# A two-layer transformer kernel: the first tiles of an attention update taken singly, ScalarE normalising them, VectorE's decoding step moved

## The diff under test

The first piece (tiles 0 and 1) of the update and of the front goes tile by tile: each tile has its own statistics, reciprocal root, addition, norm, turn, high part and remainder. Its norm is done by ScalarE (scale and shift; GpSimd works the shift out). The four tiles are turned into four banks. The second piece keeps its joint statistics and reciprocal root, but is normed, turned and split tile by tile. The five filler products become three, half of one, and one, with the single turns between them. On VectorE the decoding subtraction `dequant_lo(2)` stands right behind the second piece's addition, and `codes_join(EARLY)` moves from ahead of the update's statistics to behind the second tile's split. GpSimd does its shifts later. Semaphores that count pieces now count tiles (the doubled counts are left out below).

```diff
+        def turned_early(t):
+            return ps[:, (2, 3, T0, T1)[t], 0:D].rearrange("p (k c) -> p k c", k=KC)
...
-            keep_clock(5)
-            pe.wait_ge(S["u_added"], 1)
-            front(FB)
+
+            def early_turn(t):
+                pe.wait_ge(S["f_xn"], 2 * FB + t + 1)
+                for k in range(KC):
+                    last = pe.transpose(turned_early(t)[:, k, :], xn[:, t // PT, t % PT, k * P:(k + 1) * P], ident[:])
+                last.then_inc(S["f_turned"], 1)
+
+            keep_clock(3)
+            early_turn(0)
+            keep_clock(1, width=PW)
+            early_turn(1)
+            keep_clock(1)
...
-            pe.wait_ge(S["f_lo"], FB + 1)
-            mlp_pre(0, first, False, ((0, ""),))
-            pe.wait_ge(S["u_added"], 2)
-            front(FB + 1)
-            mlp_pre(0, first, False, ((1, ""),))
-            mlp_pre(1, first, False)
-            pe.wait_ge(S["f_lo"], FB + 2)
+            pe.wait_ge(S["f_lo"], 2 * (FB + 1))
+            mlp_pre(0, first, False)
+            pe.wait_ge(S["u_added"], 2 * 2)
+            early_turn(2)
+            mlp_pre(1, first, False, ((0, ""),))
+            early_turn(3)
+            mlp_pre(1, first, False, ((1, ""),))
+            pe.wait_ge(S["f_lo"], 2 * (FB + 2))
             mlp_pre(0, rest)
...
-            front(FB)
-            front(FB + 1)
+
+            def early_norm(t):
+                act.wait_ge(S["f_shift"], t + 1)
+                act.wait_ge(S["f_turned"], 2 * (FB - 1))
+                act.activation(xn[:, 0, t, :], x[:, t, :], ACT.Identity, scale=frstd[:, 0, t:t + 1],
+                               bias=fshift[:, t:t + 1]).then_inc(S["f_xn"], 1)
+
+            def early_hi(t):
+                act.wait_ge(S["f_turned"], 2 * FB + t + 1)
+                act.activation(xh[0][:, :, tokens(t)], turned_early(t), ACT.Copy).then_inc(S["f_hi"], 1)
+
+            early_norm(0)
+            early_hi(0)
+            early_norm(1)
+            early_hi(1)
+            early_hi(2)
+            early_hi(3)
...
-            codes(EARLY)
-            update_stats(UA, "u_turned", 1)
-            update_stats(UA + 1, "u_turned", 2)
-            add_and_stats(UA, FB)
+            codes_spread(EARLY)
+
+            def early_update(t):
+                dve.wait_ge(S["u_turned"], 2)
+                dve.bn_stats(ustats[:, 0, t, 0:6], update_source(UA)[:, t, :]).then_inc(S["u_stats"], 1)
+                dve.wait_ge(S["u_stats"], t + 1)
+                dve.bn_aggr(umv[:, 0, t, :], ustats[:, 0, t, :]).then_inc(S["u_mv"], 1)
+
+            def early_add(t):
+                dve.wait_ge(S["u_rstd"], t + 1)
+                dve.scalar_tensor_tensor(x[:, t, :], update_source(UA)[:, t, :], urstd[:, 0, t:t + 1], x[:, t, :],
+                                         ALU.mult, ALU.add).then_inc(S["u_added"], 1)
+
+            def early_stats(t):
+                dve.wait_ge(S["u_added"], t + 1)
+                dve.wait_ge(S["f_mv"], 2 * FB)
+                dve.wait_ge(S["f_xn"], 2 * (FB - 1))
+                dve.bn_stats(fstats[:, 0, t, 0:6], x[:, t, :]).then_inc(S["f_stats"], 1)
+                dve.wait_ge(S["f_stats"], 2 * FB + t + 1)
+                dve.bn_aggr(fmv[:, 0, t, :], fstats[:, 0, t, :]).then_inc(S["f_mv"], 1)
+
+            def early_lo(t):
+                dve.wait_ge(S["f_hi"], 2 * FB + t + 1)
+                dve.tensor_tensor(xl[0][:, :, tokens(t)], turned_early(t), xh[0][:, :, tokens(t)].bitcast(F32),
+                                  ALU.subtract).then_inc(S["f_lo"], 1)
+
+            def later_norm(t):
+                dve.wait_ge(S["f_rstd"], 2 * (FB + 2))
+                dve.wait_ge(S["f_turned"], 2 * FB)
+                dve.tensor_scalar(xn[:, 1, t - PT, :], x[:, t, :], fmv[:, 1, t - PT, 0:1], frstd[:, 1, t - PT:t - PT + 1],
+                                  ALU.subtract, ALU.mult).then_inc(S["f_xn"], 1)
+
+            early_update(0)
+            early_update(1)
+            update_stats(UA + 1, "u_turned", 4)
+            early_add(0)
+            early_stats(0)
+            early_add(1)
+            early_stats(1)
             update_add(UA + 1)
-            front_norm(FB)
-            dve.wait_ge(S["u_added"], UA + 2)
+            dequant_lo(2)
+            early_lo(0)
+            dve.wait_ge(S["u_added"], 2 * (UA + 2))
             front_stats(FB + 1)
-            front_lo(FB)
-            front_norm(FB + 1)
-            dequant_lo(2)
-            front_lo(FB + 1)
-            update_stats(UA + 2, "u_turned", 3)
-            update_stats(UA + 3, "u_turned", 4)
+            early_lo(1)
+            codes_join(EARLY)
+            later_norm(2)
+            later_norm(3)
+            early_lo(2)
+            early_lo(3)
+            update_stats(UA + 2, "u_turned", 6)
+            update_stats(UA + 3, "u_turned", 8)
...
-            updates(UA)
-            front(FB)
+            def early_update_rstd(t):
+                pool.wait_ge(S["u_mv"], t + 1)
+                pool.tensor_tensor(urstd[:, 0, t:t + 1], umv[:, 0, t, 1:2], neghalf[:, 0:1], ALU.pow) \
+                    .then_inc(S["u_rstd"], 1)
+
+            def early_rstd(t):
+                pool.wait_ge(S["f_mv"], 2 * FB + t + 1)
+                pool.wait_ge(S["f_xn"], 2 * (FB - 1))
+                pool.tensor_tensor(frstd[:, 0, t:t + 1], fmv[:, 0, t, 1:2], neghalf[:, 0:1], ALU.pow) \
+                    .then_inc(S["f_rstd"], 1)
+                pool.wait_ge(S["f_rstd"], 2 * FB + t + 1)
+                pool.tensor_scalar(fshift[:, t:t + 1], fmv[:, 0, t, 0:1], frstd[:, 0, t:t + 1], -1.0,
+                                   ALU.mult, ALU.mult).then_inc(S["f_shift"], 1)
+
+            early_update_rstd(0)
+            early_update_rstd(1)
+            update_rstd(UA + 1)
+            early_rstd(0)
+            early_rstd(1)
             front(FB + 1)
+            update_shift(UA)
+            update_shift(UA + 1)
```

More of the change, by code:

```diff
@@ L90, in build_program @@
         frstd, top = place("frstd", [P, 2, PT], F32, top)
+        fshift, top = place("fshift", [P, PT], F32, top)
         ustats, top = place("ustats", [P, 2, PT, 9], F32, top)
@@ L265, in build_program @@
                  "idle_ready half_ready wa_hi wa_lo "
-                 "eps_ready f_stats f_mv f_rstd f_xn f_turned f_hi f_lo "
+                 "eps_ready f_stats f_mv f_rstd f_shift f_xn f_turned f_hi f_lo "
                  "u_turned u_stats u_mv u_rstd u_shift u_off u_added g_stats g_mv g_rstd g_added g_shift g_off h_stats h_mv h_rstd h_xn h_turned h_hi h_lo x_shifted end_stats end_mv end_rstd end_mean end_centred end_added "
@@ L383, in front @@
             def front(F):
-                pe.wait_ge(S["f_xn"], F + 1)
-                turn_piece(T0 + F % 2, xn[:, F % 2]).then_inc(S["f_turned"], 1)
+                pe.wait_ge(S["f_xn"], 2 * (F + 1))
+                turn_piece(T0 + F % 2, xn[:, F % 2]).then_inc(S["f_turned"], 2)
             def attention_turn(U):
@@ L396, in attention_turn @@
                         last = pe.transpose(update_source(UA + U)[:, t, k * P:(k + 1) * P], qT[:, k, at:at + P], ident[:])
-                last.then_inc(S["u_turned"], 1)
+                last.then_inc(S["u_turned"], 2)
             pe.wait_ge(S["idle_ready"], 1)
@@ L426, in _ @@
                     if n == 0:
-                        pe.wait_ge(S["f_lo"], 2 * g + 1)
+                        pe.wait_ge(S["f_lo"], 2 * (2 * g + 1))
                         project(g, i, m, bank, first)
-                        pe.wait_ge(S["f_lo"], 2 * g + 2)
+                        pe.wait_ge(S["f_lo"], 2 * (2 * g + 2))
                         project(g, i, m, bank, rest).then_inc(S["proj"], 1)
@@ L434, in _ @@
                     if g == 0 and n == 3:
-                        pe.wait_ge(S["f_lo"], 2)
+                        pe.wait_ge(S["f_lo"], 2 * 2)
                         front(2)
@@ L441, in _ @@
             keep_clock(1)
-            pe.wait_ge(S["f_lo"], 4)
+            pe.wait_ge(S["f_lo"], 2 * 4)
             for U in range(2 * NG):
                 attention_turn(U)
-            keep_clock(5)
-            pe.wait_ge(S["u_added"], 1)
-            front(FB)
+            def early_turn(t):
[8 more added lines that the diff above has]
+            keep_clock(1)
             def mlp_pre(n, w=slice(0, GW), done=True, halves=((0, "pre_ready"), (1, "up_ready"))):
@@ L485, in _ @@
                 if n + 2 == FC:
-                    pe.wait_ge(S["f_lo"], FB + 4)
+                    pe.wait_ge(S["f_lo"], 2 * (FB + 4))
                 if n + 2 < NG * FC:
@@ L491, in _ @@
                 if n == 0:
-                    pe.wait_ge(S["u_added"], 4)
+                    pe.wait_ge(S["u_added"], 2 * 4)
                 if n == FC:
@@ L575, in _ @@
             pe.wait_ge(S["wc_lo"], 2)
-            pe.wait_ge(S["f_lo"], FCC + 2)
+            pe.wait_ge(S["f_lo"], 2 * (FCC + 2))
             kv(0)
@@ L579, in _ @@
             q_projection(0)
-            pe.wait_ge(S["u_added"], UB + 3)
```

(73 more changed lines are left out.)

## The computation

```python
x = x + _layernorm(_L0_attn_ref(_layernorm(x), W, b))      # the change acts on this sum ...
x = x + _layernorm(_L0_ffn_ref(_layernorm(x), ...))        # ... and on the inner norm here
x = x + _layernorm(_L1_attn_ref(_layernorm(x), Wq, Wk, Wv, Wu, Wo))
x = x + _layernorm(_L1_ffn_ref(_layernorm(x), ...))        # top 2 of 8 experts

def _L0_attn_ref(x, W, b):
    q, k, v = split(x @ W + b, 3)
    qn = q / norm(q, axis=1); kn = k / norm(k, axis=1)
    return qn * sum(kn * v, axis=1)                         # q times one factor per column

def _L0_ffn_ref(x, ...):                                    # weights in packed 4-bit codes
    return (gelu(x @ Wg.T) * (x @ Wu.T)) @ Wd.T             # 256 -> 2048 -> 256
```

## Baseline

| | |
|---|---|
| Time, median of 3 runs | 261.94 us (261.04 to 289.08) |
| Time of the profiled execution | 262.26 us |
| Span of its slowest core (core 0) | 260.3 us |
| Spans of cores 0 to 7 | 260.3, 257.6, 259.2, 257.8, 258.6, 258.6, 258.0, 258.6 us |
| Mean granted TensorE clock, core 0; the others | 0.993; 0.997 to 1.000 |
| TensorE busy | 246.3 us, 95% of the span |
| VectorE, ScalarE, GpSimd busy | 180.4, 126.2, 94.0 us |
| The chain that ended last | TensorE 82%, VectorE 7%, ScalarE 4% |

### Profiler output for the unedited kernel

One profiled execution on the slowest core, in us unless ns is written; L12 is line 12 of the kernel. 1 busy time (PEld: TensorE's weight loads), 2 busy tenths in 40 slices (PEclk: granted clock), 3 DMA queues, 4 the chain that ended last, 5 costly groups with the idle time before them and its releaser, 6 DMA issues.

```text
span 260.3 us, 4117 instructions; the slowest of 8 cores (257.6 to 260.3 us)
## 1 busy us (share of the span) xinstructions
PE 246.3 (95%) x1467; PEld 211.9 (81%) x1467; DVE 180.4 (69%) x410; ACT 126.2 (48%) x236; POOL 94.0 (36%) x121
## 2 busy tenths in 40 slices
PE   7999798999999999999998999999999979999993
PEld 5888448888888888888887888889888648999993
DVE  4889877988989955517796342447974686557765
ACT  2689903475464543333514244553434463566323
POOL 3167445776867650004391001801300241610003
PEclk9999989999999999999999999999999999999999
DMA  5963300132231014000000039000000000000002
GB/s 140 234 191 97 121 0 5 60 119 92 93 86 37 3 20 182 3 0 0 3 0 0 0 109 350 8 3 0 0 0 3 0 0 4 0 0 0 3 3 81
DMA packets 8387, 13.32 MB, mean 51 GB/s; under 512 B 1408, under 2 KB 7456, under 8 KB 8112
## 3 DMA queue, kind: packets, MB, share of 16 engines
q1 hardware_dynamic: 8368, 13.06, 16.4%
HBM read 12.53 MB, written 0.52 MB: 50 GB/s over the span
## 4 chain that ended last, share of the span: by engine, by line
PE 82%; DVE 7%; ACT 4%; issue 4%; DMA 1%; POOL 0%; SPq 0%; DVEq 0%; POOLq 0%; ACTq 0%
PE ps L363 25%; PE ps L365 24%; PE ps L364 24%; PE ps L373 3%; PE ps L379 2%; DMA x<-x_in 1%; DVE xn L988 1%; PE ps L643 1%; DVE ps L1080 1%; PE ps L518 1%; PE ps L396 1%; PE ps L557 1%; ACT qT L803 1%; ACT ps L768 1%; ACT ps L762 1%
## 5 line engine op out<-in xcount | busy, mean ns | idle before, releaser
L363 PE MATMUL ps<-xl,wfh 128*128 128x512 f32 (+1 forms) x136 | 52.6, 387 | 2.7 <-DVE xl L996 1.4
L364 PE MATMUL ps<-xh,wfh 128*128 128x512 f32 (+1 forms) x136 | 51.8, 381 | 0.0
L365 PE MATMUL ps<-xh,wfl 128*128 128x512 f32 (+1 forms) x136 | 51.8, 381 | 0.0
L822 ACT ACTIVATE hh<-hid 128x512 fp32r<-128x512 f32 x32 | 20.2, 632 | 49.0 <-DVE hid L1153 49.0
L1159 DVE TENSOR_TENSOR hl<-hid,hh 128x512 fp32r<-128x512 f32 x32 | 29.3, 916 | 15.4 <-ACT hh L822 15.4
L365 PE MATMUL ps<-wfh,hl 128*128 128x256 f32 x128 | 36.2, 283 | 0.0
L364 PE MATMUL ps<-wfh,hh 128*128 128x256 f32 x128 | 36.2, 283 | 0.0
L363 PE MATMUL ps<-wfl,hh 128*128 128x256 f32 x128 | 36.0, 281 | 0.0
L1153 DVE TENSOR_TENSOR hid<-hid,ps 128x512 f32<-128x512 f32 x32 | 21.7, 677 | 20.0 <-PE ps L365 12.7
L1515 POOL TENSOR_TENSOR weight<-code,sc 128x384 f32<-128x384 fp8e4 x32 | 32.1, 1026 | 9.2 <-DVE code L1055 9.2
L363 PEld LDWEIGHTS ps<-xl,wfh 128*128 128x128 f32 x136 | 25.6, 189 | 7.4 <-DVE xl L996 1.6
(11 more groups left out here) (209 smaller groups left out, 560.6 us busy)
## 6 DMA issues: line engine op xcount, KB each, us to landing
pk<-packed SPq DMA_DIRECT2D x16, 192.0 KB, 2.5
sc<-scales SPq DMA_DIRECT2D x16, 192.0 KB
w1raw<-w SPq DMA_DIRECT2D x1, 1408.0 KB, 8.2
w2raw<-w SPq DMA_DIRECT2D x1, 1408.0 KB, 12.8
x<-x_in SPq DMA_DIRECT2D x4, 256.0 KB, 4.1
wcraw<-wl SPq DMA_DIRECT2D x1, 1024.0 KB, 5.4
waraw<-wqkv SPq DMA_DIRECT2D x3, 256.0 KB, 4.5
out<-x SPq DMA_DIRECT2D x4, 128.0 KB, 1.8
```

Of the source, the lines that this page charges most:

```text
L363: pe.matmul(dst, ah, bl, start=start and k == 0, stop=False, skip_group_check=not group_check)
L364: pe.matmul(dst, ah, bh, start=False, stop=False, skip_group_check=not group_check)
L365: last = pe.matmul(dst, al, bh, start=False, stop=stop and k == n - 1, skip_group_check=not group_check)
L822: act.activation(hh[n % SLOTS][:], hid[par][:], ACT.Copy).then_inc(S["hid_hi"], 1)
```

## Forecast, written ahead of the run

TensorE was taken to bound the kernel; a start 0.85 us earlier (2.1 on core 0), less some 0.3, leaves about 0.55, perhaps 1.5 at low clock; 0.9 off 261.5 gives 260.6 us, range 259.6 to 261.9.

## On the chip

The kernel now needs 0.56% more time.

The changed kernel takes 262.69 us (median of 9 runs, 262.39 to 263.97) against 261.29 us before on the same chip: ratio 1.0056, 95% interval 1.0039 to 1.0074. It is 1.4 us slower, where 0.9 us less was predicted.

A forecast was written before the change was run, and what follows sets the result against it.

The forecast's parts named there:

- The start comes about 8.5 us behind the scaling.: Before TensorE's first gate product: VectorE's path puts it about 8.5 us after scaling, 0.85 earlier undisturbed, 2.1 on core 0.
- the way to the first addition: On VectorE, from the scaling of qT to the first addition: counted as 3.05 us, 3.24 in the rows.
- Some 0.3 us are given back by the serial turns of tiles 2 and 3.: On TensorE, between half-width products: turning and splitting tiles 2 and 3 in series makes it wait some 0.3 us.
- About 0.55 us stays.: Net gain before the first gate product after the give-back: about 0.55 us on undisturbed cores.
- The gain should last to the end, TensorE being full.: After the first gate product: TensorE is full, so the gain, 0.9 us in all, should last to the end.
- More than 0.55 for cores with a low clock.: Before the first gate product, on a core with a low clock: perhaps 1.5 us stays.
- The rival that was named, a halved clock at the first products: Thinner filler halves the clock at some 24 first products, costing 2.9 us, for 263.5 us; no separate chance given.

## Afterwards

### Why the prediction was wrong

Times here are medians over the eight cores of one profiled execution and count from VectorE's scaling of qT, just ahead of the changed stage, to two points: the start, which is the feed-forward's first gate product on TensorE, and the hidden product, which is VectorE's first product on the hidden layer. On every core of every kernel measured the hidden product begins 0.11 to 0.13 us after TensorE's 36th product from the start has ended.

The prediction said 260.6 us, 0.9 less: the start 0.85 us earlier on an undisturbed core, 0.3 of that given back at once, the remaining 0.55 kept to the end, and something more for cores with a low clock. Measured were 262.69 us for 261.29, 1.4 more.

**The main cause is in the stage: the start came 0.15 us earlier (9.21 for 9.36), not 0.85, and the way from it to the hidden product grew by 0.64 us (5.57 for 4.93), not by 0.3.** So the stage lost 0.48 us where 0.55 was to be won. Two losses of much the same size, by addresses and outside the spans, were put at nothing without a reason. In shares:

- **The stage itself lost 0.41 us.** With the new tile of shifts placed behind all others, so that all other addresses were the old ones, the hidden product came 14.70 us behind the scaling, against 14.29 in the kernel before.
- **The new tile moved nearly every later tile by 32 bytes, which cost about 0.4 us more.** Placing it last gave back 0.41 us: 0.07 up to the hidden product, 0.05 to VectorE's last product on the hidden layer, 0.29 behind it. The unused tile alone, in the kernel before, cost 0.52 us over the same three stretches. The prediction had not looked at where the new tile lay.
- **The time outside the spans grew by 0.46 us**, from 1.88 to 2.34 between the longest span of a core and the measured time. It stayed at 2.2 to 2.3 in every kernel that kept the single handling of the first tiles. An unused semaphore did not bring it about (1.85), nor did the new tile (1.81); 40 more recorded instructions brought 0.14. Its cause is not settled.

Together 0.41, 0.41 and 0.46 make 1.28 of the 1.4 us, whose own interval is 1.0 to 1.9 us (0.39% to 0.74% of 261.3). The sum joins figures of different kinds and chips (the 1.88 was measured beside the experiments, where the kernel before took some 0.6 us longer than beside the result; of its executions beside the result only the profiled one has its spans on record, with 1.96), so that it nearly comes out is a sign and no proof.

Point by point:

- *"The start comes about 8.5 us behind the scaling."* It came at 9.21. The sum counted VectorE's instructions only. On VectorE 0.42 us was idle, ahead of the split of tile 1, and without that the start would have been at 8.79; the rest of the miss is in the count itself (3.05 for the way to the first addition, measured 3.22). The idle time came from a path that was left out: GpSimd's shift of tile 1, ScalarE's norm, the turn, the high part. The shift took 1.01 us, for which the sum had no term, because it ran beside VectorE's decoding subtraction; with the subtraction put behind the norms of tiles 2 and 3 it took 0.27 us, and the start came at 8.79. The Trainium skill says in "SBUF — State Buffer", section "Who interferes with whom", that a VectorE instruction with two SBUF inputs contends with a GpSimd instruction that reads SBUF; the trace agrees: 1.01 against 0.27 us, and 0.79 us for another small GpSimd instruction once the subtraction stood there. ScalarE's norm also took 0.60 us a tile, where VectorE's took 0.73 for two.
- *"Some 0.3 us are given back by the serial turns of tiles 2 and 3."* It was 0.64. The two single turns cost TensorE no more than the joint one did (0.44 against 0.45 us from start to start). The wait for the split of tile 3 cost 0.48: the profile's idle column shows 0.23, but the product behind it started 0.50 us after the one ahead and the next 0.22 later, where the step is 0.12. Only six products stood behind tile 3's turn to cover its split, 18 behind the joint turn before. The other 0.15 or so is the longer step from product to product: with nothing but the unused tile put into the kernel before, the same 36 products took 4.70 us from the first start to the last in place of 4.55. Placing the tile last in the changed kernel gave back half of that, 0.07.
- *"About 0.55 us stays."* This is the step that failed in principle: a lead of the start was taken to last by itself. It lasts only if the second piece (tiles 2 and 3) is ready as much earlier, and it was not. With joint handling and the decoding subtraction put back and the new tile last, the start came 0.57 us earlier than before and the hidden product only 0.07: the second piece's norm ended 9.92 us behind the scaling, 9.95 before, and TensorE stood still for it in front of the turn. The second piece's turn began 10.07 us behind the scaling there and 10.16 in the kernel before, so in that order there was hardly 0.1 us to win. In the changed order more products stand ahead of the turns, and the wait lies behind them, at the split of tile 3. There the hidden product does follow the start (with the subtraction put back alone both came 0.41 us earlier), but it came 5.57 us behind it both times.
- *"The gain should last to the end, TensorE being full."* What holds for a gain holds for a loss: of the 0.48 us at the hidden product nothing was made up later, and 0.4 came on top.
- *More than 0.55 for cores with a low clock.* No core of the changed kernel's profile had one in this stage, so this is open. With the subtraction put back one core's granted clock was 0.84 in the 6.3 us up to the start, and it came there 0.94 us behind the others; in the kernel before, core 0 had 0.89 in the last 7.1 us and came 1.24 us behind. The thinner filler does not remove that loss.
- *The rival that was named, a halved clock at the first products, did not appear:* the granted clock was 1.00 in the stage on core 0, and all eight cores needed 14.74 to 14.80 us to the hidden product.

### What to carry to other kernels

When a pipeline takes pieces in turn on one engine, look for the piece whose chain ends last before speeding up the first; here the second piece's norm, 9.95 us behind the scaling, did not move, and a start 0.57 us earlier was lost in a wait at its turn. Price a wait on TensorE from product start to product start: 0.23 us in the idle column was 0.48 here. Before moving an instruction with two SBUF inputs on VectorE, look at which GpSimd instructions will run beside it and who waits for them. Place new small tiles behind all others, so that the others keep their addresses, and measure a tile's address as a change of its own.

### What the runs showed that was not expected

- Moving nearly all tiles by 32 bytes cost 0.41 us in the changed kernel and 0.52 in the one before, of about 259. Behind VectorE's last product on the hidden layer, where the code is the same, it was 0.3 us. The traces show where it goes: into TensorE's step from product to product. Over the last 21 steps before the hidden product the mean was 113.3 ns on 29 of 32 cores of the four kernels with the old addresses and no wait there, and 117.8 on the other three; with the tile in the way and the joint turn it was 117.2 to 118.8 ns on all 24 cores. The activations of these products lie ahead of the new tile and did not move, the decoded weights did. Behind the hidden layer the products with `w1`, summed from start to start, take 16.23 to 16.27 us in the five kernels with the old addresses and 16.45 to 16.47 in the five with the moved ones; those with `w2` take 16.02 to 16.03 in all ten. Why the address changes the step is not shown.
- The measured time exceeds the longest span by 1.88 us on average before, within 1.76 to 1.96 in every execution, and by 1.97 to 2.49 in the changed kernel. A change can lose time where no profile row stands.
